# A new order for the image end of a two-layer attention kernel: value half, both key halves, value half, and the low outputs of two quarters ahead in a second set of PSUM banks

## What was changed

The order of TensorE's work at the image end becomes: first half of the value convolution, both halves of the key convolution with the key and query rows among them, second half of the value convolution with the first attention matmuls of the high branch in it, then seven of the eight low output tiles of the first two quarters with the second attention matmuls behind the first of them. Odd quarters get a bank set of their own (`OUT_SETS`), so that the low tiles of quarter q+1 follow the high tiles of quarter q. ScalarE makes the high parts of three of the four value windows inside units 9 to 11 and the fourth early in the end; the next `up_high` follows the first tile of a quarter, no longer the third. VectorE makes the horizontal upsampling of quarter 0 near the start of the image end. SyncE stores all four quarters ahead of the last three loads of the next image. The last image has no loads behind it. No arithmetic is added or removed. Some changes of bank numbers and of the counts waited for are left out below.

```diff
@@ -178,7 +178,9 @@
         pooled = stage[:, 1088:2112]
         resid = stage[:, 1088:2112]
         kbuf = [stage[:, h * CHUNK:(h + 1) * CHUNK] for h in range(HCH)]
-        OUT_BANKS = (0, 1, 6, 4)
+        V_ORDER = (1, 2, 0, 3)
+        OUT_SETS = ((0, 6, 3, 1), (2, 7, 4, 5))
+        K_BANKS, ST_BANKS, V_BANKS = (3, 4), (2, 7), (0, 1)
         SP_BANK = 7
         SETS = ((0, 1, 2), (3, 4, 6))
 
@@ -313,10 +315,14 @@
             sp.wait_ge(d_kept, 32)
             with sp.Fori(0, B - 1) as b:
                 load_d(b)
-                for c2 in range(NCH // 2):
-                    store(b, c2)
-                    sp.wait_ge(up_l, b * 4 + min(2 * c2 + 2, 4))
-                    apart(sp)
+                store(b, 0)
+                sp.wait_ge(up_l, b * 4 + 2)
+                apart(sp)
+                load(b + 1, 0)
+                store(b, 1)
+                store(b, 2)
+                store(b, 3)
+                for c2 in range(1, NCH // 2):
                     load(b + 1, c2)
             load_d(B - 1)
             with sp.Fori(0, NCH // 2) as c2:
@@ -594,7 +600,7 @@
             with pe.Fori(0, B) as b:
 
                 for s in range(2):
-                    pe.wait_ge(r_out, b * 16 + (1 if s == 0 else 4))
+                    pe.wait_ge(r_out, b * 16 + (1 if s == 0 else 3))
                     project(b, 0, s, True)
                 with pe.Fori(1, NCH // 2) as c2:
                     for s in range(2):
@@ -630,60 +636,78 @@
                 pe.wait_ge(border, b * 6 + 6)
                 pe.wait_ge(pad_l, b * 4 + 4)
                 pe.wait_ge(head_d, b * (HEAD * NUNIT) + HEAD * (NUNIT - 1))
-                half_conv(ps[:, 0, :], 0, 0, range(0, 3))
+                key_w, value_w = 0, 9 * P
+                half_conv(ps[:, V_BANKS[0], :], value_w, 0, range(0, 6))
                 spectral(b, 22)
-                half_conv(ps[:, 0, :], 0, 0, range(3, 4))
+                half_conv(ps[:, V_BANKS[0], :], value_w, 0, range(6, 9)).then_inc(cv_ps, 1)
+                pe.wait_ge(head_d, b * (HEAD * NUNIT) + HEAD * NUNIT)
+                half_conv(ps[:, K_BANKS[0], :], key_w, 0, range(0, 3))
                 spectral(b, 23)
-                half_conv(ps[:, 0, :], 0, 0, range(4, 9)).then_inc(cv_ps, 1)
+                half_conv(ps[:, K_BANKS[0], :], key_w, 0, range(3, 6))
+                spectral(b, 24)
+                half_conv(ps[:, K_BANKS[0], :], key_w, 0, range(6, 9)).then_inc(cv_ps, 1)
                 low_gram(b, QK_NO[NUNIT - 1])
-                spectral(b, 24)
-                half_conv(ps[:, 1, :], 0, 1, range(0, 3))
-                pe.wait_ge(cv_out, b * 4 + 1)
-                transposes(ps[:, 0, :], kbuf[0], QT).then_inc(t_ps, 1)
-                half_conv(ps[:, 1, :], 0, 1, range(3, 9)).then_inc(cv_ps, 1)
-                w = nine(D_ST2)
-                pe.wait_ge(head_d, b * (HEAD * NUNIT) + HEAD * NUNIT)
-                fold_weights(b, 0)
-                for h in range(HCH):
+
+                def key_rows(h):
+
+                    pe.wait_ge(cv_out, b * 4 + 2 + h)
+                    transposes(ps[:, K_BANKS[h], :], kbuf[h], QT).then_inc(t_ps, 1)
+
+                def query_rows(h):
+
                     pe.wait_ge(sp_lo, b * NS + len(SPLIT) + 1 + h)
-                    if h == 1:
-                        pe.wait_ge(cv_out, b * 4 + 2)
-                        transposes(ps[:, 1, :], kbuf[1], QT).then_inc(t_ps, 1)
+                    w = nine(D_ST2)
                     for i in range(QT):
                         z = slice(h * CHUNK + i * P, h * CHUNK + (i + 1) * P)
-                        last = three(ps[:, 3 + h, i * P:(i + 1) * P], ring[:, z], ring[:, 1024:2048][:, z], dhi[:, w], dlo[:, w],
+                        last = three(ps[:, ST_BANKS[h], i * P:(i + 1) * P], ring[:, z], ring[:, 1024:2048][:, z], dhi[:, w], dlo[:, w],
                                      True, True)
                     last.then_inc(t_ps, 1)
-                pe.wait_ge(sp_z, b * 2 + 2)
-                half_conv(ps[:, 2, :], 9 * P, 0, range(9)).then_inc(cv_ps, 1)
-                for h in range(HCH):
-                    pe.wait_ge(t_l, b * 20 + 18 + 2 * h)
-                    last = gram(H2[h], L2[h], h == 0, h == 1)
-                last.then_inc(g_ps, 1)
-                half_conv(ps[:, 7, :], 9 * P, 1, range(9)).then_inc(cv_ps, 1)
-                def output(c2, s, low):
+
+                half_conv(ps[:, K_BANKS[1], :], key_w, 1, range(0, 4))
+                key_rows(0)
+                query_rows(0)
+                half_conv(ps[:, K_BANKS[1], :], key_w, 1, range(4, 9)).then_inc(cv_ps, 1)
+                query_rows(1)
+                fold_weights(b, 0)
+                half_conv(ps[:, V_BANKS[1], :], value_w, 1, range(0, 2))
+                key_rows(1)
+                half_conv(ps[:, V_BANKS[1], :], value_w, 1, range(2, 6))
+                pe.wait_ge(f_lo, b * 2 + 2)
+                pe.wait_ge(t_l, b * 20 + 18)
+                gram(H2[0], L2[0], True, False)
+                half_conv(ps[:, V_BANKS[1], :], value_w, 1, range(6, 9)).then_inc(cv_ps, 1)
+
+                def output(q, s, low):
 
                     co = slice((s % 2) * P, (s % 2 + 1) * P)
-                    px = bass.ds(c2 * (2 * CHUNK) + (s // 2) * CHUNK, CHUNK)
+                    at = q * (2 * CHUNK) + (s // 2) * CHUNK
+                    px = slice(at, at + CHUNK)
                     hi, lo = (vl_hi, vl_lo) if low else (up_hi, up_lo)
                     w_h, w_l = fold[0 if low else 1]
-                    return three(ps[:, OUT_BANKS[s], :], w_h[:, co], w_l[:, co], hi[:, px], lo[:, px], low, not low)
-
-                pe.wait_ge(f_lo, b * 2 + 2)
+                    return three(ps[:, OUT_SETS[q % 2][s], :], w_h[:, co], w_l[:, co], hi[:, px], lo[:, px], low, not low)
+
                 pe.wait_ge(vl_l, b * 4 + 4)
-                for s in range(4):
+                output(0, 0, True)
+                pe.wait_ge(t_l, b * 20 + 20)
+                gram(H2[1], L2[1], False, True).then_inc(g_ps, 1)
+                for s in (1, 2):
                     output(0, s, True)
+                pe.wait_ge(cv_out, b * 4 + 4)
+                output(0, 3, True)
+                for s in range(3):
+                    output(1, s, True)
                 fold_weights(b, 1)
                 pe.wait_ge(f_lo, b * 2 + 3)
-                pe.wait_ge(up_l, b * 4 + 1)
-                for s in range(4):
-                    output(0, s, False).then_inc(r_ps, 1)
-                with pe.Fori(1, NCH // 2) as c2:
-                    pe.wait_ge(up_l, b * 4 + c2 + 1)
+                for q in range(4):
+                    if q == 1:
+                        output(1, 3, True)
+                    elif q:
+                        for s in range(4):
+                            pe.wait_ge(r_out, b * 16 + (q - 2) * 4 + (4 + s + 1))
+                            output(q, s, True)
+                    pe.wait_ge(up_l, b * 4 + q + 1)
                     for s in range(4):
-                        pe.wait_ge(r_out, b * 16 + c2 * 4 + (s + 1))
-                        output(c2, s, True)
-                        output(c2, s, False).then_inc(r_ps, 1)
+                        output(q, s, False).then_inc(r_ps, 1)
 
 
         @block.scalar
@@ -754,17 +778,20 @@
                 act.wait_ge(k_unit, b * 10 + QK_NO[u] + 1)
                 act.activation(H1[:, :, 0:P], y_qk[:, :, 0:P], ACT.Copy).then_inc(t_h, 1)
 
-            def values_hi(b, i):
-
-                if i == 0:
-                    act.wait_ge(u_ps, b * (3 * NUNIT) + 3 * NUNIT)
+            def values_hi(b, k):
+
+                i = V_ORDER[k]
+                act.wait_ge(head_d, b * (HEAD * NUNIT) + HEAD * (3 * i + 2))
+                if k < 3:
+                    act.wait_ge(u_ps, b * (3 * NUNIT) + 3 * 9)
+                else:
                     act.wait_ge(g_ps, b * 9 + 8)
                 act.activation(v_px(vl_hi, i), v_src(i), ACT.Copy).then_inc(vl_h, 1)
 
             def k_square_h(b, h):
 
-                act.wait_ge(t_ps, b * 4 + (1, 3)[h])
-                act.activation(kbuf[h], ps[:, h, :], ACT.Square).then_inc(k_sq, 1)
+                act.wait_ge(t_ps, b * 4 + (1, 4)[h])
+                act.activation(kbuf[h], ps[:, K_BANKS[h], :], ACT.Square).then_inc(k_sq, 1)
 
             def k_unit_h(b, h):
 
...
@@ -881,54 +908,52 @@
                         tail_unit(b, u - 1)
                     if u >= SP_UNIT:
                         spectral(b, 2 * (u - SP_UNIT) + 1)
+                    if u >= 9:
+                        values_hi(b, u - 9)
                 u = NUNIT - 1
                 tail_squares(b, u)
                 tail_query(b, u)
                 spectral(b, 22)
                 tail_unit(b, u)
                 zhi = ring[:, 0:1024]
+                evac(v_h[:, 0:CHUNK], V_BANKS[0], bscaled[:, 4:5], b * 4 + 1)
                 for h in range(HCH):
                     act.wait_ge(sp_z, b * 2 + h + 1)
```

(104 more changed lines are left out.)

## What the kernel has to compute

```python
x = _L0_conv_ref(x, ...)                      # softmax(q^T k) v + x, 4 images of 256 x 64 x 64
B, E, H, W = x.shape
x1, x2 = (x[:, :E // 2], x[:, E // 2:])
q_l = conv2d(x1, wq, bq, pad=1) * BNS
k_l = conv2d(x1, wk, bk, pad=1) * BNS
v_l = conv2d(x1, wv, bv, pad=1) * BNS
q_h = spectral_transform(x2, w_st1, w_stfu, w_st2) * BNS
k_h = conv2d(x2, wk2, bk2, stride=2, pad=1) * BNS
v_h = conv2d(x2, wv2, bv2, stride=2, pad=1) * BNS
attn_h = channel_attn(q_h, k_h, v_h, temperature)   # l2n(q) l2n(k)^T * t, softmax, times v, 8 heads
attn_l = channel_attn(q_l, k_l, v_l, temperature)
attn_h = upsample2x_align(attn_h)
attn = jnp.concatenate([attn_h, attn_l], axis=1)
return conv2d(attn, w_out, b_out)
```

## The kernel as it stood

| | before |
|---|---|
| median of 3 runs | 2982.65 us (2982.16 to 2983.21) |
| profiled execution, its own time | 2984.36 us |
| span of its core | 2982.6 us, 59057 instructions |
| TensorE matmul busy | 2863.3 us (96%) |
| VectorE busy | 2096.3 us (70%) |
| ScalarE busy | 1549.7 us (52%) |
| GpSimd busy | 584.9 us (20%) |
| mean granted TensorE clock | 0.984 of full speed |
| chain that ended last | PE 87%, DVE 6%, issue 4%, DMA 1%, ACT 1% |

### Its profile

One profiled execution on the slowest core, in us unless ns is written; L12 is line 12 of the kernel. 1 busy time (PEld: TensorE's weight loads), 2 busy tenths in 40 slices (PEclk: granted clock), 3 DMA queues, 4 the chain that ended last, 5 costly groups with the idle time before them and its releaser, 6 DMA issues.

```text
span 2982.6 us, 59057 instructions
## 1 busy us (share of the span) xinstructions
PE 2863.3 (96%) x20372; PEld 2665.8 (89%) x20372; DVE 2096.3 (70%) x3563; ACT 1549.7 (52%) x2770; POOL 584.9 (20%) x770
## 2 busy tenths in 40 slices
PE   5999999998899999999889999999988999999998
PEld 5899999997699999999669999999967999999996
DVE  5677777686667777767667777766766777776775
ACT  4555555534555555553455555555345555555534
POOL 2245002361300000235120000114412000011441
PEclk9999999999999999999989999999989999999999
DMA  2200000101200000010120000001011000000101
GB/s 74 79 12 8 0 0 0 55 1 43 72 1 0 0 0 0 0 55 1 43 72 1 0 0 0 0 0 55 1 51 64 1 0 0 0 0 0 55 2 57
DMA packets 22781, 60.02 MB, mean 20 GB/s; under 512 B 1890, under 2 KB 4196, under 8 KB 21348
## 3 DMA queue, kind: packets, MB, share of 16 engines
q1 hardware_dynamic: 22628, 58.14, 5.5%
HBM read 37.36 MB, written 20.77 MB: 19 GB/s over the span
## 4 chain that ended last, share of the span: by engine, by line
PE 87%; DVE 6%; issue 4%; DMA 1%; ACT 1%; DVEq 0%; SPq 0%; ACTq 0%
PE ps L420 17%; PE ps L422 16%; PE ps L421 16%; PE ps L344 8%; PE ps L351 7%; PE ps L332 7%; PE ps L333 6%; PE ps L334 6%; DVE vlo L937 1%; DVE mx L967 1%; PE ps L462 1%; DMA out<-stage 1%; DMA image<-x 1%; PE ps L357 1%; PE ps L406 0%
## 5 line engine op out<-in xcount | busy, mean ns | idle before, releaser
L420 PE MATMUL ps<-vhi,ring 128*128 128x258 f32 x4096 | 1160.5, 283 | 0.7
L422 PE MATMUL ps<-vhi,ring 128*128 128x258 f32 x4096 | 1157.2, 283 | 0.0
L421 PE MATMUL ps<-vlo,ring 128*128 128x256 f32 x4096 | 1152.9, 281 | 0.0
L937 DVE TENSOR_TENSOR ring<-ps,ring 128x512 fp32r<-128x512 f32 x1084 | 739.9, 683 | 582.1 <-ACT ps L789 567.8
L788 ACT ACTIVATE ring<-ps 128x512 fp32r<-128x512 f32 x1024 | 612.9, 599 | 843.8 <-PE ps L344 843.8
L421 PEld LDWEIGHTS ps<-vlo,ring 128*128 128x128 f32 x4096 | 775.7, 189 | 44.8
L420 PEld LDWEIGHTS ps<-vhi,ring 128*128 128x128 f32 x4096 | 776.9, 190 | 36.3 <-DVE stage L1035 6.5
L422 PEld LDWEIGHTS ps<-vhi,ring 128*128 128x128 f32 x4096 | 776.3, 190 | 0.0
L789 ACT ACTIVATE ps<-ps 128x512 f32<-128x512 f32 x1024 | 607.2, 593 | 0.0
L961 DVE TENSOR_REDUCE mx<-ps 128x1 f32<-128x512 f32 x896 | 591.4, 681 | 0.7 <-PE ps L351 0.6
L344 PE MATMUL ps<-qk 128*128 (+1 forms) x1024 | 414.0, 405 | 8.8 <-DVE ring L937 6.2
(11 more groups left out here) (232 smaller groups left out, 3996.5 us busy)
## 6 DMA issues: line engine op xcount, KB each, us to landing
image<-x SPq DMA_DIRECT2D x32, 512.0 KB, 4.9
out<-stage SPq DMA_DIRECT2D x64, 256.0 KB, 2.6
vhi<-d_store SPq DMA_DIRECT2D x4, 1952.0 KB, 8.6
vlo<-d_store SPq DMA_DIRECT2D x4, 1952.0 KB, 12.9
stage<-weights SPq DMA_DIRECT2D x4, 488.0 KB, 3.8
d_store<-whi SPq DMA_DIRECT2D x1, 1952.0 KB, 6.1
d_store<-wlo SPq DMA_DIRECT2D x1, 1952.0 KB, 12.3
stage<-weights SPq DMA_DIRECT2D x6, 288.0 KB, 3.0
```

Source lines behind the costliest of these rows:

```text
L420: pe.matmul(ps[:, qt, 0:VC], hi, vhi_t[:, t, :], start=(t == 0), stop=False)
L421: pe.matmul(ps[:, qt, 0:C], hi, vlo_t[:, t, :], start=False, stop=False)
L422: last = pe.matmul(ps[:, qt, 0:VC], lo, vhi_t[:, t, :], start=False, stop=(t == NT - 1))
L937: return dve.tensor_tensor(o, a, f(b_), ALU.subtract)
```

## Timing with the edit

The changed kernel takes 2936.08 us (median of 4 runs, 2934.70 to 2936.87), against 2982.40 us for the kernel before beside it (2981.34 to 2983.21).

A forecast was written before the change was run, and what follows sets the result against it. TensorE was taken to bound the kernel almost everywhere except at the end of an image. Savings of 4 x 4.2 us for images and 3 x 4 us for transitions made 29 us, so 2954 us, range 2938 to 2972.

The forecast's parts named there:

- faster, through the quarters and the transitions: Whole kernel: about 4 us saved per image and 4 us per image transition; chance 0.93 of over 0.2% faster.
- a charge of 3 us an image for the late attention matrix: Image end: second attention matrix comes some 7 us later, behind the whole value convolution; 3 us an image charged against the gains.
- the shorter rounds, 7.2 us: Output quarters of each image: 4.4 us saved by a shortened loop over two quarters, 2.8 us in the last quarter.
- the pace: Output quarters: VectorE's own work sets about 6.7 to 7 us a quarter instead of 9.2 us, saving 4.4 us for two.
- the tiles ahead: Last output quarter: only high tiles are left, so 12 matmuls at 0.23 us save 2.8 us.
- A stretch that the forecast called free of stops: Image end up to the first output tiles: TensorE never idle, so reordering the convolutions gains nothing by itself.
- Transitions: 12 us forecast: Three image transitions: stores ahead of loads let TensorE go straight on, saving 3.0 us idle and about 1 us lower clock each.

## Review

### Why the prediction was wrong

**The main cause.** The kernel got 46 us faster, 2982.4 to 2936.1 us, mostly because the last three output quarters of each image no longer wait. In the kernel before, a quarter's upsampled image was split for TensorE only after the third tile of the quarter ahead of it had been moved out, so that each round took 9.2 us and TensorE stood still in it. The stretch from the start of quarter 1 to the last output matmul took 24.3 us and takes 15.8 us: 8.5 us on each of four images, 34 us. The second cause is the order of stores and loads at the three transitions between images, 10 us by the traces. The order of the convolutions, which is the largest part of the diff, adds little: with the old order put back and the rest of the change kept, the kernel took 2938.5 us (2936.2 to 2945.0).

**Forecast: faster, through the quarters and the transitions.** Right in kind. With only the line moved that splits the next quarter behind the first tile, the kernel took 2960.95 us beside 2984.4 us, and the stretch took 18.53 us. The low tiles ahead take it from there to 15.8 us, by 12 matmuls. With only the order of stores changed, it took 2971.4 us beside 2984.4 us.

**Step that failed: a charge of 3 us an image for the late attention matrix.** The forecast took 3 us from each image because the second matrix of the high branch would come some 7 us later and VectorE would wait for it. Distances here are counted from one long VectorE operation in the last units of an image. VectorE does wait (2.47 us), and its chain of operations on the matrix starts 85.4 us from there instead of 83.4 us and ends 3.0 us later. But the time was not set there before. The chain had its result long before TensorE came to fold it, behind the four low tiles. Before, second image, VectorE's last step and TensorE's fold:

```profile
1461.14 0.29 DVE L1170 TENSOR_SCALAR attn<-attn,stat 128x128 f32<-128x128 f32 x1
```

```profile
1464.64 0.59 PE L584 MATMUL ps<-cst,attn 128*128 128x256 f32 x2
```

And after:

```profile
1452.57 0.29 DVE L1200 TENSOR_SCALAR attn<-attn,stat 128x128 f32<-128x128 f32 x1
```

```profile
1452.91 0.70 PE L590 MATMUL ps<-cst,attn 128*128 128x256 f32 x2 [0.18 <-DVE attn L1200]
```

Before, 3.2 us lie between the two (1464.64 - 1461.43); after, 0.05 us (1452.91 - 1452.86). The later matrix used up that slack and no more: the fold comes 89.9 us from the count's start before and 89.7 us after, and the first high tile at 91.4 us in both. Quarter 1 starts 0.3 us earlier instead of 3 us later. That is 3.3 us an image, 13 of the 18 us by which the forecast was too small. The slack could be read from the timeline of the kernel before; the forecast added a delay on one engine without asking who waited for its result, and when.

TensorE itself came to the fold at nearly the same time in both kernels because two changes cancel. The three low tiles of quarter 1 that now stand ahead of the fold are nine matmuls, 2.1 us, and a stop of 2.08 us at the start of the image end is gone. Each shows by itself. With the new order but no tiles ahead, TensorE stood 2.3 us before the fold, waiting for the matrix, and the first high tile still came at 91.4 us: the late matrix took back what the closed stop would have given. With the tiles ahead but the old order, the matrix was ready 5.3 us before TensorE came to it, TensorE was late by the three tiles, and the first high tile came at 93.5 us.

**Step mis-sized: the shorter rounds, 7.2 us, measured 8.5 us.** 4.4 us were forecast for the pace and 2.8 us for the tiles ahead. The kernel with the one line moved shows 5.8 us for the pace (24.30 - 18.53), and the tiles give 2.7 us. The forecast had VectorE's own work set the new pace, 9.2 us less an idle time of 2.55 us. That idle time belongs to the round before the one whose length was taken; in that one VectorE idles 5.42 us. And VectorE doesn't set the pace of the new rounds: TensorE has work all through the 18.5 us and the 15.8 us, so its own matmuls set the time. Of the 5.8 us, 3.6 us are two stops of TensorE of 1.82 us. The other 2.1 us are for the most part clock: 72 matmuls at a spacing of 0.2335 us make 16.8 us, and above that, beside the two stops, there are 3.8 us in the 24.3 us before and 1.7 us in the 18.5 us. In the kernel before, the spacing is 0.43 us for eight matmuls right behind the stop of 3.93 us ahead of quarter 1, and for eight more from 1.3 us behind the first stop of 1.82 us, two of them here:

```profile
1484.09 0.63 PE L332 MATMUL ps<-qk,qmax 128*128 x1
1484.52 0.63 PE L333 MATMUL ps<-qk,qmax 128*128 x1
```

Behind the second stop of 1.82 us it stays at 0.23 us. So a stop can cost twice, in itself and in slower matmuls behind it, and in the rounds the forecast priced no clock. The Trainium skill says of the clock in TensorE: Matmul & The Clock Gate, in Part 1: "the default state is throttled, and activity releases the throttle." The trace agrees: the spacing goes from 0.43 us back to 0.23 us while TensorE works on.

**A stretch that the forecast called free of stops.** It said that TensorE is never idle up to the first output tiles. It stood for 2.08 us near the start of every image end, waiting for the spectral branch, and in the third image a stretch at a granted clock of 0.62 followed, which made that image 2.9 us longer. The new order closes this stop. With the new order alone the kernel took 2977.9 us beside 2984.4 us.

**Transitions: 12 us forecast, 10 us in the two traces, 18 us by removal.** From the last output matmul of an image to the long VectorE operation in the last units of the next one, the three transitions took 614.7, 617.2 and 615.7 us before and 612.3, 612.7 and 612.9 us after: 9.8 us in all. TensorE was to go straight on, and it still stops there, for 1.3 to 1.5 us. With only the order of stores changed it did go straight on (0 to 0.18 us), and the transitions took 14.7 us less. With the old order of stores put back into the changed kernel it took 2954.2 us, 18 us more, and the three transitions 19.0 us more. The two parts lean on each other: faster quarters reach the blocked stage slots sooner and wait longer there (TensorE stopped for 4.1 to 5.0 us, where it was 1.3 to 3.0 us before the change).

**The sum.** 4 x 8.5 us for the quarters, 4 x 0.3 us for their start, 2.9 us for the slow stretch in the third image and 9.8 us for the transitions make 47.9 us, beside 48.6 us between the two profiled spans and 46.3 us between the medians.

What stays open: the position of the high split and the tiles ahead were not put back in the changed kernel by themselves. In its trace the high split waits 1.4 to 2.1 us for GpSimd in each quarter, so its place there may matter little; that is argued and not tried. On the kernel before, the moved line alone took 2960.95 us, and with the bank sets and the tiles ahead added 2967.6 us, so there the tiles gained nothing; in the changed kernel their worth was not measured.

### What to carry to other kernels

Before charging a delay, find who consumes the result and when: here a result that came 3 us later cost nothing, since its consumer had come 3.2 us after it was done. In a loop over several engines, look for the step that is placed behind work it doesn't need; moving one such line gave half of what a diff through every engine gave. And when the work ahead of a shared resource gets faster, price that resource again: by the traces the same order of stores cost 15 us over three transitions in the slow kernel and 19 us in the fast one (13 and 18 us by the medians, whose intervals overlap).

### What the runs showed of the hardware

The same stop of TensorE doesn't cost the same each time. In the kernel with the old order of the convolutions and the rest of the change, a stop of 2.1 us at the same place was followed by a granted clock of 1.00 in the first image and of 0.62 in the later ones (half speed, 1.2 GHz, for part of the stretch), and quarter 1 then began 101.1 us instead of 98.2 us behind the long VectorE operation in the last units, 2.9 us later. The runs of one kernel differ with their clock: in the 19 runs of the kernel before, the mean granted clock goes from 0.987 in the fastest (2977.0 us) to 0.982 in the slowest (2990.0 us). The stops may be what makes it vary. The spread was 13 us for the kernel before with its stop in each image (2977.0 to 2990.0 us, 19 runs), 2.2 us for the changed kernel without it (2934.7 to 2936.9 us, 4 runs) and 5.0 us with the new order alone (10 runs), but the 4 runs of the kernel before beside the changed one spread by only 1.9 us. The kernels ran in different groups and in different numbers, so the spreads are a hint and not a measurement of the cause. A small change to such a kernel needs many runs on both sides: the runs of the kernel before differ by up to 13 us.
